# Set-up merged into the projection block, second-layer key parts kept on chip, third group loaded in the first attention

### Which function is being tuned?

```python
def _xattn(x, ctx, ...):            # 16 heads of 8; layer 1 has a causal mask
    q = _layernorm(x) @ Wq + bq
    k, v = ctx @ Wk + bk, ctx @ Wv + bv
    return softmax(q @ k.T / sqrt(8)) @ v @ Wo + bo
x = x + _L0_xattn_ref(_layernorm(x), ctx_1024, ctx_1024, ...)
x = x + _L0_ffn_ref(_layernorm(x), gate_w, expert_w)      # top 1 of 8 experts, one matrix each
x = x + _L1_xattn_ref(_layernorm(x), ctx_1024, ctx_1024, ...)
x = x + _L1_ffn_ref(_layernorm(x), router_w, gate_proj, up_proj, down_proj)   # top 2 of 8 experts
```

### What was edited?

`prepare` is gone. Its loads, its turning of the weights and its masks are spread over `project`, in which the first inputs are asked for first and the weights needed first go out on the queues of SyncE and ScalarE. `pick` is made small on GpSimd and widened by VectorE. The key parts of the second layer stay in SBUF, in the room of the last layer's expert weights, and are stored in the first attention by the sync queue, ahead of the loads of the expert weights. `project` loads the first attention's groups 0 and 1 only, after the stores of groups 2 and 4; group 2 is loaded at the start of the first attention, and the scores wait for each group alone. `project` no longer waits for its stores at its end. The halves of the masks are copied in the first attention, and the output bias is added to x there too, by GpSimd.

```diff
+        expert1_w = sb("expert1_w", [128, E * (2 * F + len(FCH) * D)])
+        late_keys = expert1_w[:].bitcast(BF16)
+        late_keys = [late_keys[:, g * 3 * GT:(g + 1) * 3 * GT].rearrange("p (c t) -> p c t", c=3) for g in range(NG)]
...
+        def load_early(eng, l, g):
+            for side in "kq":
+                eng.wait_ge(stored[side][g % 2], STORED * (g // 2 + 1))
+                load_side(eng, l, g, side, early_in[l][g])
...
-        def prepare():
...
                 @block.sync
                     load(FIRST)
+                    first(w_raw[1][:], a["L0_xattn_w_k"])
+                    first(w_raw[2][:], a["L0_xattn_w_v"])
+                    first(bv[0][:], by_column("L0_xattn_b_v"))
                     load(FIRST.after())
                     load(FIRST.after().after())
+                    later_on(...)      # eight more
                     for n in range(NG):
                         if n + 3 < NG:
                             load(Group((n + 3) // 2, (n + 3) % 2))
                         store(Group(n // 2, n % 2))
-                        if n >= 2 and n - 2 < QK_BUFS:
-                            early(n - 2)
-                    for s in kq_out[0] + kq_out[1]:
-                        sp.wait_ge(s, STORED * (NG // 2))
+                        if n in (2, 4):
+                            load_early(sp, 0, n // 2 - 1)
...
                 @block.tensor
+                    pe.wait_ge(made, 1)
+                    turn_context(FIRST)
+                    pe.wait_ge(first_in, FIRST_IN)
+                    turn_weights(*((w_raw[i][:], D) for i in range(3)))
+                    turn_rows(FIRST)
+                    for n in range(NG):
+                        g = Group(n // 2, n % 2)
+                        if n + 1 < NG:
+                            turn_context(g.after())
+                            turn_rows(g.after())
+                        if n == 0:
+                            pe.wait_ge(w_kept, 1)
                         products(g)
+                        if n == 1:
+                            pe.wait_ge(rest_in, REST_IN)
+                            turn_weights((w_raw[3][:], D), *((e_raw[:, e, :], D) for e in range(3)))
...
                 @block.scalar
+                    first(w_raw[0][:], a["L0_xattn_w_q"])
+                    first(...)         # six more
                     apply(FIRST)
                     apply(FIRST.after())
                     keep(FIRST)
+                    act.wait_ge(first_in, FIRST_IN)
...
                 @block.vector
+                    stats(FIRST)
+                    dve.wait_ge(first_in, FIRST_IN)
+                    dve.tensor_copy(by_digit(wk[1]), by_head(qk_raw[1][:]))
+                    dve.wait_ge(w_turned, 1)
+                    dve.tensor_copy(by_digit(wk[0]), by_head(w_bank[:, D:2 * D]))
+                    dve.tensor_copy(by_digit(wq[0]), by_head(w_bank[:, 0:D]))
+                    dve.tensor_copy(wv[0][:], w_bank[:, 2 * D:3 * D]).then_inc(w_kept, 1)
+                    stats(FIRST.after())
                     for n in range(NG):
                         if n + 2 < NG:
                             stats(g.after().after())
                         rests(g)
                         keep_values(g)
...
                 @block.gpsimd
                         for i in range(3):
                             cut(g, i)
-                        bias(g)
+                        if n < 2:
+                            pool.memset(values[n][:, :, :, DH:VW], 1.0)
...
         def attention(...)
+                if not causal:
+                    load_early(sp, l, QK_BUFS - 1)
+                    for g in range(NG):
+                        store_parts(sp, k_parts[1][g], late_keys[g], late_out)
+                    for a in range(2):
...
+                            sp.dma_start(future_h[to, k, :], future[of, :]).then_inc(halved, 16)
+                            sp.dma_start(later_h[to, k, :], later[of, :]).then_inc(halved, 16)
+                        sp.dma_start(ident4h[to, :, :], ident4[0:HALF, :, 0:HALF]).then_inc(halved, 16)
                 for g in range(QK_BUFS, NG):
                     load(g)
...
                         if n // G < QK_BUFS:
-                            pe.wait_ge(early_in[l], QK_BUFS * QK_IN)
+                            pe.wait_ge(early_in[l][n // G], QK_IN)
...
                 for n in range(-AHEAD, END):            # VectorE
+                    if not causal and seq(n - 3) and (n - 3) % G == 0:
+                        dve.wait_ge(biased, (n - 3) // G + 1)
                     if seq(n - 3):
                         add(n - 3)
...
                     if not causal and seq(n + 2):       # GpSimd
                         split(n + 2)
+                    if not causal and seq(n) and n % G == 0:
+                        bias(n // G)
...
         def experts0, on_sync
+                sp.wait_ge(late_out, STORED * NG)
                 load_weights()
...
-        prepare()
         project()
```

More of the change, by code:

```diff
@@ L209, in build @@
         filled = nc.alloc_semaphore(name="filled")
-        gate_up_w, down_w = sb("gate_up_w", [128, E, 2, F]), sb("down_w", [128, E, len(FCH), D])
+        expert1_w = sb("expert1_w", [128, E * (2 * F + len(FCH) * D)])
+        gate_up_w = expert1_w[:, 0:E * 2 * F].rearrange("p (e k f) -> p e k f", e=E, k=2)
+        down_w = expert1_w[:, E * 2 * F:].rearrange("p (e c d) -> p e c d", e=E, c=len(FCH))
+        late_keys = expert1_w[:].bitcast(BF16)
+        late_keys = [late_keys[:, g * 3 * GT:(g + 1) * 3 * GT].rearrange("p (c t) -> p c t", c=3) for g in range(NG)]
+        late_out, halved = nc.alloc_semaphore(name="late_out"), nc.alloc_semaphore(name="halved")
+        stored = {side: [nc.alloc_semaphore(name=f"stored_{side}{p}") for p in range(2)] for side in "kq"}
         gate_w, up_w = gate_up_w[:, :, 0, :], gate_up_w[:, :, 1, :]
@@ L220, in build @@
         values = [sb(f"values{l}", [128, B, H, VW], to=attn) for l in range(2)]
-        early_in = [nc.alloc_semaphore(name=f"early_in{l}") for l in range(2)]
+        early_in = [[nc.alloc_semaphore(name=f"early_in{l}{g}") for g in range(QK_BUFS)] for l in range(2)]
         def load_side(eng, l, g, side, signal):
@@ L234, in store_parts @@
         def store_parts(eng, to, tile, signal):
-            eng.dma_start(to.rearrange("c d h t -> (d h) c t"), tile[:]).then_inc(signal, 16)
-        def prepare():
[L240 to L340, removed]
@@ L391, in project @@
             part0, rest0, part1, part2, v_sum = (sem(f"pj_{k}") for k in ("part0", "rest0", "part1", "part2", "v_sum"))
-            kq_out = [[sem(f"pj_kq_out{p}{i}") for i in range(3)] for p in range(2)]
             with ExitStack() as own, nc.Block() as block:
@@ L396, in project, with parts_of, kept_before @@
                 c_g, c_t, x_t = two("c", [128, G, D]), two("ct", [128, GT]), two("xt", [128, GT])
[L397 removed]
+                parts = {i: [sb(f"pj_parts{p}{i}", [128, 3, GT], BF16, own) for p in range(2)] for i in (0, KEYS)}
                 rest = [sb(f"pj_rest{i}", [128, GT], to=own) for i in range(3)]
[L399 to L401 removed]
+                ct_bank, xt_bank, kq_bank, v_bank, w_bank = bank[0], bank[1], bank[2:5], bank[5:7], bank[7]
+                w_raw = [sb(f"w_raw{i}", [128, D], to=own) for i in range(4)]
+                qk_raw = [sb(f"qk_raw{i}", [128, D], to=own) for i in range(2)]
+                e_raw = sb("e_raw", [128, E, D], to=own)
+                g_raw = sb("g_raw", [E, D], to=own)
+                pick_few = sb("pick_few", [128, H2], BF16, own)
+                items = [(wk[0], bk[0]), (wk[1], bk[1]), (wq[0], bq[0])]
+                out_of = {0: ("k", k_parts[0]), KEYS: ("q", q_parts)}
+                by_row = lambda name: a[name].rearrange("(h d) -> d h", d=DH)
+                by_column = lambda name: a[name].partition_broadcast(128)
+                FIRST_IN, REST_IN = 16 * 10, 16 * 8
                 def x_of(g):
                     return x_res[:, g.n * G:(g.n + 1) * G, :]
+                def parts_of(g, i):
+                    return parts[i][g.p][:] if i in parts else late_keys[g.n]
                 def part(g, i, k):
[L408 removed]
+                    return parts_of(g, i)[:, 2 - k if i < KEYS else k, :]
+                def kept_before(eng, g, i):
+                    if i in out_of:
+                        eng.wait_ge(stored[out_of[i][0]][g.p], earlier(g.turn * STORED))
                 @block.sync
@@ L416, in load, with first, later_on @@
                         sp.dma_start(x_of(g), rows(a["x"], g)).then_inc(x_in[g.p], 16)
+                    def first(to, src):
+                        sp.dma_start(to, src, allow_slow_non_contiguous=True).then_inc(first_in, 16)
+                    def later_on(to, src):
+                        sp.dma_start(to, src, allow_slow_non_contiguous=True).then_inc(rest_in, 16)
                     def store(g):
-                        for i, (_, _, to) in enumerate(items):
```

(155 more changed lines are left out.)

20 lines of the change are left out of this document (11 added, 9 removed).

### What did one profiled run look like?

How to read it: one execution, slowest core, us unless ns; L and a number is a source line. 1 busy time by engine, 2 the same in 40 slices (tenths; PEclk the granted TensorE clock), 3 DMA queues, 4 the chain that set the end, 5 groups by cost and what they waited for, 6 DMA issues and landing times.

```text
span 782.2 us, 23089 instructions
## 1 busy us (share of the span) xinstructions
PE 625.4 (80%) x8333; PEld 478.4 (61%) x8333; DVE 472.7 (60%) x1255; ACT 391.5 (50%) x901; POOL 322.4 (41%) x523
## 2 busy tenths in 40 slices
PE   1475467999988799999899999999731999999970
PEld 1253245777766555454466777666521999999970
DVE  1263337777775356767767888888553555555535
ACT  0484434777766434444356666666720444444430
POOL 5284451011011034544223256665773455555550
PEclk9998676999998999999799999999955999999995
DMA  2369860334484103576722534400111222222219
GB/s 76 109 210 210 200 215 2 83 105 102 108 238 87 42 39 132 184 263 227 294 95 58 103 105 108 106 29 25 33 45 55 56 68 61 66 67 62 62 33 322
DMA packets 65406, 87.66 MB, mean 112 GB/s; under 512 B 11528, under 2 KB 52752, under 8 KB 65296
## 3 DMA queue, kind: packets, MB, share of 16 engines
q1 hardware_dynamic: 56720, 75.11, 33.6%
q0 software_dynamic: 4352, 8.99, 3.7%
q10 hardware_dynamic: 4224, 2.10, 0.9%
HBM read 43.99 MB, written 41.96 MB: 110 GB/s over the span
## 4 chain that ended last, share of the span: by engine, by line
PE 49%; DVE 20%; issue 6%; ACT 4%; POOL 2%; DMA 2%; SPq 0%; ACTq 0%; POOLq 0%; DVEq 0%
PE bank L1600 12%; DVE nm L952 10%; PE bank L1608 6%; PE bank L1459 4%; PE bank L727 4%; PE bank L683 4%; PE bank L738 3%; PE bank L749 2%; PE bank L709 2%; PE bank L712 2%; PE bank L666 2%; POOL sorted_in L1157 2%; PE bank L745 1%; ACT pr L833 1%; DVE e0ch L1428 1%
## 5 line engine op out<-in xcount | busy, mean ns | idle before, releaser
L833 ACT ACTIVATE pr<-bank 128x512 f32<-128x512 f32 x256 | 147.0, 603 | 77.0 <-PE bank L712 76.6
L952 DVE TENSOR_REDUCE nm<-bank 128x8 f32<-128x1024 f32 x128 | 155.8, 1222 | 38.8 <-PE bank L683 38.1
L1600 PE MATMUL bank<-exxt,qq 128*128 128x128 f32 (+1 forms) x864 | 109.8, 278 | 0.9 <-ACT exxt L1638 0.7
L1600 PEld LDWEIGHTS bank<-exxt,qq 128*128 128x128 f32 (+1 forms) x864 | 101.8, 186 | 1.4 <-ACT exxt L1638 1.1
L1574 POOL DMA_INDIRECT results<-exy,exre x72 | 71.0, 986 | 31.7 <-issue 31.3
L727 PE MATMUL bank<-pr,values 128*9 128x128 f32 x2048 | 81.7, 279 | 0.0
L709 PE MATMUL bank<-qq,kk 48*128 48x128 bf16 x1024 | 76.0, 222 | 1.7 <-ACT pr L833 1.5
L712 PE MATMUL bank<-mt,pick 64*128 64x128 bf16 x1024 | 76.1, 222 | 0.0
L1675 DVE TENSOR_TENSOR exhi<-bank,exsi 128x384 f32<-128x384 f32 x72 | 40.2, 558 | 58.0 <-PE bank L1600 46.7
L1459 PE MATMUL bank<-e0ch,expert_w 128*128 128x512 f32 x128 | 69.1, 622 | 7.5 <-DVE e0ch L1428 7.5
L1157 POOL DMA_INDIRECT sorted_in<-rrrow,rrpli x64 | 63.1, 986 | 16.9 <-issue 16.9
(11 more groups left out here) (213 smaller groups left out, 1161.3 us busy)
## 6 DMA issues: line engine op xcount, KB each, us to landing
sorted_in<-values SPq DMA_DIRECT2D x25, 715.0 KB, 5.8
k_parts<-pj_parts SPq DMA_DIRECT2D x16, 384.0 KB, 5.1
kk<-k_parts SPq DMA_DIRECT2D x64, 96.0 KB
qq<-q_parts SPq DMA_DIRECT2D x64, 96.0 KB
exx<-sorted_in SPq DMA_DIRECT2D x72, 65.0 KB
kk<-k_parts SPq DMA_DIRECT2D x64, 64.0 KB
qq<-q_parts SPq DMA_DIRECT2D x64, 64.0 KB
q_parts<-pj_parts SPq DMA_DIRECT2D x8, 384.0 KB, 5.5
```

Source lines behind the costliest of these rows:

```text
L833: act.activation(probs[c], st_bank[(n * NC + c) % ST][:], ACT.Exp, scale=scale).then_inc(exp_s, 1)
L952: dve.tensor_reduce(neg_max[n % 2][:, u * 2 * C4:(u + 1) * 2 * C4], score_banks(n, u).rearrange("q (h k) -> q h k", k=T), AX_X, ALU.max, n ...
L1600: mm = pe.matmul(to[q.p][0:fn, f * T:(f + 1) * T], own_w[q.p][:, w0 + f0:w0 + f0 + fn], x, start=True, stop=True)
```

### How long did it take before?

| | |
|---|---|
| median of 3 runs | 787.4 us (781.1 to 790.53) |
| span of the profiled execution | 782.2 us |
| busy: PE, PEld, DVE | 625.4, 478.4, 472.7 us |
| busy: ACT, POOL | 391.5, 322.4 us |
| mean granted TensorE clock | 0.926 |

### What did the forecast say?

The projection was taken as bound by its late first load, then by ScalarE's pace and sync-queue stalls. Gains of 17 + 6.4 + 2 + 2.5 = 28 us gave 759 us, range 750 to 771.

### Did it help?

Change in run time: -3.6%.

| | before | after |
|---|---|---|
| median | 785.66 us (781.1 to 790.53, 4 runs) | 755.8 us (755.44 to 756.86, 4 runs) |
| span of the profiled execution | 782.2 us | 753.8 us |

The ratio on record is 0.9638, with a 95% interval of 0.9606 to 0.9669: the kernel takes 3.3% to 3.9% less time.

What follows compares the result with a forecast made beforehand.

Steps and rivals of the forecast that it cites:

- The serial set-up: Start of the projection: first load near 0.8 us, not 20.89; first product near 17.5, not 34.84; gain 17 us.
- The second wait for x: ScalarE's projection wait for the eighth group's x, behind the second set of early loads: goes, gaining 6.4 us.
- The first wait for x: ScalarE's projection wait for the seventh group's x, still behind the first set of early loads: the 9 us stall stays.
- The lowered clock: Projection products at the lowered clock, tied to the eighth group's x stall: about 2 us goes with that stall.
- The wait for the last stores: End of the projection: first scores no longer wait until 116.29 us for the last stores, counted as 2.5 us.
- What should cost nothing: Third group's loads and 3.1 MB of late stores on idle DMA engines, bias adds on nearly idle GpSimd: no cost.
- The rival: less traffic: A follow-up's rival: 3.1 MB of key stores back in the projection lengthens waits, 760 us or more; no chance given.

### Why was the prediction right?

The prediction said 759 us, 750 to 771, as a sum of 28 us gained in the projection, taken off the 787.4 us then measured before the change; the kernel takes 755.8 us, and the two profiled executions are 28.4 us apart. That the sum is met so closely is in part luck: of its terms the start came 0.5 us short, the lowered clock gave 1.1 us more than forecast, and a wait for a store that it did not have took 0.5 us back. The main cause, stated outright: the inputs are asked for first and not after the whole set-up (16.5 us at the first product), and one of two sets of early loads no longer stands ahead of an x load in the sync queue (a wait of 6.4 us gone, and with it 3.1 us in which products ran at the lower clock).

- **The serial set-up, put at 17 us: 16.5.** The first product came at 18.31 us instead of 34.84. The prediction let the weights take back 3 us of the 20 us by which the inputs move up; the path from the first load to the first product grew by 3.6. With the old order put back in the one block the first product came at 31.32 and the kernel took 766.44 us; with all set-up loads on one queue as well it came at 34.34, and the kernel took 769.65 us. Undone in this sequence, the order is 13.0 us at the first product, the second queue 3.0, and 0.5 us are left. The prediction reasoned from where the first load stands, which holds all three, and did not divide them. What one queue for all loads costs when the inputs go first was not tried, so the 3.0 us belong to the old order only.
- **The second wait for x, put at 6.4 us: 6.4.** ScalarE's wait of 6.42 us ahead of the sixth group's casts is gone. With the third group's early loads back in the projection it was 7.16 us, and the kernel took 762.12 us.
- **The first wait for x stays, as predicted:** 8.98 us before, 8.88 after. With that x load and its context placed ahead of the 24 early loads it vanished, waits of 2.34 and 2.50 us came up one group later, and the kernel took 746.58 us.
- **The lowered clock, put at 2 us: 3.1, of which a new store wait takes 0.5.** From the casts of the sixth group to those of the seventh it took 10.2 us before (93.66 to 103.85), at a granted clock of 0.55, and 7.1 after (70.53 to 77.63), at 1.00. From there to the eighth group's casts it took 4.4 us before and 4.9 after, with 1.53 us of waiting for a store that now stands behind the second set of early loads. The prediction did not have that wait.
- **The wait for the last stores, put at 2.5 us: 2.2 by the trace.** From the last store's issue to the first score it took 3.77 us before, 1.59 after, and 3.75 with the wait put back. The kernel with the wait put back took 754.98 us, no more than the changed one (755.8), so this term is seen in the chain only and not in the times.
- **What should cost nothing did.** From the first score to the end it is 665.9 us before and 665.6 after, with the third group's loads, the late stores and the bias adds in it. That the two agree within 0.3 us is more than could be forecast: the stretch of the first attention alone took between 149.5 and 154.4 us in eight kernels that differ little in it.
- **The rival: less traffic.** That 3.1 MB of stores left a stretch in which the DMA engines are 0.9 busy might have been the cause. With these stores issued in the projection again the kernel took 754.7 us. Sparing them there is worth some 0.6 us in the trace (from the second group's products to the first score 61.85 us with them and 61.23 without) and nothing in the times.

The landmarks add up: 16.6 us at the end of the first wait (77.30 against 60.66), 25.7 at the eighth group's casts (108.21 against 82.53), 28.1 at the first score (116.29 against 88.22). Undone one at a time, the two main parts do not give it all back in time: the start with its old order and one queue cost 13.9 us and the third group's early loads 6.3 us, 20.2 of the 29.9 us between the medians. At the first score they cost 15.4 and 7.9 us, 23.3 of the 28.1, and the wait for the stores adds 2.2 by its trace. All parts undone together were not tried.

### What carries over to other kernels?

Ask first for the data that the longest chain needs, and put set-up that is needed later behind it: the chain of waits begins with the first load that is issued, and every issue ahead of it counts. On a queue that issues in program order, look at what stands ahead of each load that an engine will wait for; 24 prefetches of 32 to 96 KB were 10 us of issuing, and moving one pair of loads ahead of them gave some 5 us at the first score. Whether less traffic helps is told by the waits and not by the DMA share: at a share of 0.9 the order of the queue decided, and the 3.1 MB of stores were worth some 0.6 us.

### What did the runs show of the hardware?

The granted clock of TensorE shifts with where the waits fall, well after the part that was changed. These are stretches of 200 to 220 us (PE, PEld, DVE, ACT, POOL busy, granted clock, DMA share, GB/s), first of the kernel after, then of the one with the third group's early loads back in the projection, then of the one with the seventh group's x ahead of the early loads:

```profile
200.00:220.00 20.00, 17.81 (x353) 13.28 (x353) 13.35 (x22) 12.09 (x29) 4.36 (x13) 0.91 0.79 191
```

```profile
200.00:220.00 20.00, 18.48 (x413) 13.47 (x413) 15.45 (x32) 13.46 (x33) 4.73 (x15) 1.00 0.97 248
```

```profile
200.00:220.00 20.00, 17.97 (x380) 12.93 (x374) 10.77 (x20) 14.73 (x36) 4.49 (x10) 1.00 0.42 93
```

The granted clock has two levels, 1.2 and 2.4 GHz, and 0.91 is a stretch with some of the lower one. The stages lie at other times in other kernels, so one such stretch alone says little; in the kernel before, the lower clock comes later:

```profile
220.00:240.00 20.00, 16.80 (x346) 12.17 (x334) 13.59 (x29) 11.24 (x28) 2.87 (x11) 0.91 0.97 254
```

From the first score to VectorE's first operation of the first expert layer it takes 154.1 us before and 153.5 after, but 150.3 and 149.5 us in the other two shown. From 80 us behind the first score to the first expert product the granted clock is 1.00 in these two and 0.95 to 0.98 in the other six kernels, which take 153.2 to 154.4 us. That fits what the one with early loads put back lost, 7.9 us at its first score and only 5.3 us in its span (759.1 against 753.8), and it is 4.0 (153.5 less 149.5) of the 5.1 us that the profiled execution with x ahead won after its first score (11.0 us in the span, 753.8 against 742.8, of which 5.9 at the first score). What decides on the lower clock there was not tried, so these microseconds cannot be counted as the edit's own.

Four projection products take 1.88 us at a granted clock of 1.00 (74.27 us in the changed kernel) and 3.62 us at 0.50 (65.10, after the long wait). The first four of all, after the idle start, take 3.45 us, though the profile's granted clock reads 1.00 there; in the other kernels that start with the inputs they take 2.37 to 2.98 us, which moves the second group's products by up to 1.1 us. That the array starts at its lower clock and activity releases it is what the Trainium skill says, "TensorE: Matmul & The Clock Gate", in What's actually happening; the durations of the first products agree, at up to 1.8 times the 1.88 us, and the granted clock of the rows does not show it.

An issue on the sync queue mostly takes 0.4 to 0.5 us here, whether it asks for 256 KB of context (0.46) or is one of 12 early loads of 32 to 96 KB (4.91 for all). Some take far longer where much is under way: 1.99 us for a context load at 53.77 us in the changed kernel, and 4.07 us for a query store at 85.15 us in the kernel before, five issues behind a set of 24 early loads. Two kernels that differ only behind the last store issued it at 83.94 and 86.63 us: the projection alone varies by 2.7 us between executions, which hides a term of 2.2 us.
